# Reordered opening of an eight-core attention kernel: loads, warm-ups, slot transfers and query halves

### Which function is being tuned?

```python
# x: (16, 512, 128); 16 heads of 8; all float32
def attn(x, wq, wk, wv, wo):
    xq = rope((x @ wq.T).reshape(B, S, 16, 8)); xk = rope((x @ wk.T).reshape(B, S, 16, 8))
    xv = (x @ wv.T).reshape(B, S, 16, 8)
    probs = softmax(einsum('bqhd,bkhd->bhqk', xq, xk) / sqrt(8))
    return einsum('bhqk,bkhd->bqhd', probs, xv).reshape(B, S, 128) @ wo.T

def reference(x, wq, wk, wv, wo, weight):
    x = layernorm(x + attn(x, wq, wk, wv, wo))
    return layernorm(x + x @ sign(weight).T)
```

### What was edited?

SyncE loads the input, the table and then wk (wk came second on ScalarE's queue). TensorE has 9 full warm-ups and no more before the table, none between table and projections, and fewer light matmuls between the pieces behind them; joined weights, values and raw projections are in another order. SyncE sends stage 0's slots (high of both sides and low of the keys, 7 in all) before those of stage 1; ScalarE sends the key side's middle ones, GpSimd the query side's middle and low. GpSimd handles the query parts in halves, and its memsets come first. ScalarE copies w_x (`round_read(1)`) before the key side's middle parts and before its slots are sent. A round of the input's layers and three fillers move by a step or two.

```diff
--- before.py
+++ after.py
@@ -47,13 +47,13 @@
 LEAD = 9
 TURN = 3
 
-WARM, LIGHT_WARM, WARM_MORE, PAUSE = 11, 2, 2, 3
+WARM = 9
 LIGHT = P // 4
 
 
 Q_SIDE, K_SIDE = 0, 1
 HIGH, MIDDLE, LOW = 0, 1, 2
-PLACED_BY_SP, PLACED_BY_ACT, PLACED_BY_POOL = 6, 1, 5
+PLACED_BY_SP, PLACED_BY_ACT, PLACED_BY_POOL = 7, 2, 3
 PLACED_STAGES, SECOND_BY_SP, SECOND_BY_POOL = 2, 9, 3
 
 PIECES = [2, 1]
@@ -128,11 +128,11 @@
 
 W_ROUNDS, INPUT_ROUNDS = 3, TILES // 2 + 1
 ROUNDS = W_ROUNDS + INPUT_ROUNDS
-ROUNDS_AT = [-8, -7, -3]
+ROUNDS_AT = [-8, -7, -4]
 LATE_RAWS_AT = [-6, -5]
 
 
-FILLERS_AT = {-4: 1, -1: 1, 0: 2, 1: 2, 2: 2, 3: 2, 4: 2, 5: 2}
+FILLERS_AT = {-3: 1, -2: 2, 0: 2, 1: 2, 2: 2, 3: 2, 4: 2, 5: 2}
 
 ROPE_AT = [-9, -4]
 REST_AT = [-1, 7]
@@ -286,8 +286,8 @@
         turned = [[sem(f"turned_{n}{b}") for n in "qk"] for b in range(BATCH)]
         part_ready = [[[sem(f"part{n}_{side}{b}") for n in range(3)] for side in "qk"] for b in range(BATCH)]
         rest_ready = [[sem(f"rest_{n}{b}") for n in "qk"] for b in range(BATCH)]
-        v_full = sem("v_full")
-        v_read = sem("v_read")
+        v_full = [sem(f"v_full{b}") for b in range(BATCH)]
+        v_read = [sem(f"v_read{b}") for b in range(BATCH)]
         v_staged = sem("v_staged")
         setup_g = sem("setup_g")
         signs_g = sem("signs_g")
@@ -376,7 +376,7 @@
 
         def place(queue, m, side, part, done):
 
-            queue.wait_ge(part_ready[0][side][part], 1 if part == LOW and side == Q_SIDE else PIECES[0])
+            queue.wait_ge(part_ready[0][side][part], PIECES[0])
             rows = slice(GH * HD * m, GH * HD * (m + 1))
             for term in terms_of(side, part):
                 queue.dma_start(qk_slot[term:P:ROW_KINDS, m, side, :, :], parts[rows, 0, side, part, :]).then_inc(done, 16)
@@ -389,7 +389,7 @@
 
                 terms = terms_of(side, part)
                 step = terms[1] - terms[0] if len(terms) > 1 else 1
-                sp.wait_ge(part_ready[b][side][part], 1 if part == LOW and side == Q_SIDE else PIECES[b])
+                sp.wait_ge(part_ready[b][side][part], PIECES[b])
                 src = parts[:, b, side, part:part + 1, :].to_broadcast([P, len(terms), SEQ])
                 sp.dma_start(qk_scr[b, side, terms[0]:terms[-1] + 1:step].rearrange("t g h r u c -> (g h r u) t c"), src) \
                     .then_inc(spread_done[b][side][part], 16)
@@ -412,6 +412,7 @@
 
             sp.dma_start(x_all[:, 0, :], x_t[0]).then_inc(x_in[0], 16)
             sp.dma_start(table_rows[:, :], table.bitcast(bf16)).then_inc(table_in, 16)
+            sp.dma_start(wk[:, :, :], wk_t).then_inc(w_in[1], 16)
             sp.dma_start(ident[:, :], ident_in).then_inc(ident_done, 16)
             sp.dma_start(wf_in[:, :], wf).then_inc(wf_in_done, 16)
             sp.dma_start(wv[:, :], wv_t).then_inc(w_in[2], 16)
@@ -422,9 +423,10 @@
 
             sp.wait_ge(fills, 4)
             place(sp, 0, Q_SIDE, HIGH, gather_done[0])
+            place(sp, 0, K_SIDE, HIGH, gather_done[0])
+            place(sp, 0, K_SIDE, LOW, gather_done[0])
             sp.wait_ge(fills, 6)
             place(sp, 1, Q_SIDE, HIGH, gather_done[1])
-            place(sp, 0, K_SIDE, HIGH, gather_done[0])
             place(sp, 1, K_SIDE, HIGH, gather_done[1])
             place(sp, 1, K_SIDE, MIDDLE, gather_done[1])
             place(sp, 1, K_SIDE, LOW, gather_done[1])
@@ -493,7 +495,8 @@
                 if step >= SCORE_PAIRS:
                     pe.wait_ge(s_read, step - SCORE_PAIRS + 1)
                 elif step:
-                    pe.wait_ge(v_read, BATCH)
+                    for b in range(BATCH):
+                        pe.wait_ge(v_read[b], 1)
                 if u == 0 and c == 0:
                     if m == 0:
                         pe.wait_ge(placed_by_pool, PLACED_BY_POOL * 16)
@@ -605,7 +608,7 @@
             def values(b):
                 for t in range(TILES):
                     mm = pe.matmul(values_banks[b][:, P * t:P * t + P], x_all[:, b, P * t:P * t + P], wv[:, :], start=True, stop=True)
-                mm.then_inc(v_full, 1)
+                mm.then_inc(v_full[b], 1)
 
             def raw_projection(n):
                 side, swapped = divmod(n, 2)
@@ -621,39 +624,36 @@
 
             pe.wait_ge(warm_set, 1)
             warm_up(WARM)
-            light(LIGHT_WARM, 7)
             pe.wait_ge(table_in, 16)
             for swapped in range(2):
                 pe.matmul(banks[:, 3 + swapped, :], table_rows[:, SEQ + P * swapped:SEQ + P * swapped + P], table_rows[:, 0:SEQ],
                           start=True, stop=True).then_inc(table_full, 1)
-            warm_up(WARM_MORE)
             pe.wait_ge(x_in[0], 16)
             pe.wait_ge(w_in[Q_SIDE], 16)
             for swapped in range(2):
                 for n in range(PIECES[0]):
                     pe.matmul(projected(Q_SIDE, swapped, n)[0], wq[:, swapped, :], x_all[:, 0, piece(0, n)],
                               start=True, stop=True).then_inc(qk_full, 1)
-            light(PAUSE - 1, 7)
             pe.wait_ge(w_in[K_SIDE], 16)
             pe.wait_ge(table_read, 2)
             for swapped in range(2):
                 pe.matmul(banks[:, 2 + swapped, :], wk[:, swapped, :], x_all[:, 0, :], start=True, stop=True).then_inc(qk_full, 1)
-            pe.wait_ge(x_in[1], 16)
+            light(2, 7)
             pe.wait_ge(qk_read, 2 * PIECES[0])
+            join_weights(0)
             pe.wait_ge(w_in[2], 16)
-            join_weights(0)
-            join_weights(1)
-            light(PAUSE, 0)
             pe.wait_ge(qk_read, 3 * PIECES[0])
             values(0)
-            light(PAUSE, 0)
+            join_weights(1)
+            light(1, 0)
+            pe.wait_ge(x_in[1], 16)
             raw_projection(0)
-            light(PAUSE, 0)
+            light(1, 0)
             join_weights(2)
             raw_projection(1)
             pe.wait_ge(qk_read, 4 * PIECES[0])
             values(1)
-            light(2, 0)
+            light(1, 0)
 
             for at in range(-LEAD, TAIL_AT):
                 if (n := maxima_at(at)) is not None:
@@ -750,7 +750,6 @@
                     act.activation(probs[:, m % 2, c, u, h, :], next(shifted_banks), ACT.Exp, scale=SCALE).then_inc(p_ready, 1)
 
             act.dma_start(wq[:, :, :], wq_t).then_inc(w_in[0], 16)
-            act.dma_start(wk[:, :, :], wk_t).then_inc(w_in[1], 16)
 
             def high(b, side):
                 for n in range(PIECES[b]):
@@ -781,14 +780,14 @@
                 act.wait_ge(table_full, swapped + 1)
                 act.copy(cos_sin[:, swapped, :], banks[:, 3 + swapped, :]).then_inc(table_read, 1)
             high(0, Q_SIDE)
+            middle(0, Q_SIDE)
             round_read(0)
-            middle(0, Q_SIDE)
             high(0, K_SIDE)
+            round_read(1)
             middle(0, K_SIDE)
-            round_read(1)
+            act.wait_ge(fills, 4)
+            place(act, 0, K_SIDE, MIDDLE, placed_by_act)
             raw_copy(0)
-            act.wait_ge(fills, 4)
-            place(act, 0, K_SIDE, LOW, placed_by_act)
             round_read(2)
             raw_copy(1)
 
@@ -899,8 +898,8 @@
             minus_high(K_SIDE)
             low(K_SIDE)
             for b in range(BATCH):
-                dve.wait_ge(v_full, b + 1)
-                dve.tensor_copy(v_nat[:, b, :, :], values_banks[b].rearrange("p (t d) -> p t d", d=D)).then_inc(v_read, 1)
+                dve.wait_ge(v_full[b], 1)
+                dve.tensor_copy(v_nat[:, b, :, :], values_banks[b].rearrange("p (t d) -> p t d", d=D)).then_inc(v_read[b], 1)
 
             def reciprocals(o_rows, d, ts, done):
 
@@ -962,6 +961,13 @@
             pool.memset(warm[:, :].bitcast(fp32), 0.0).then_inc(warm_set, 1)
             pool.memset(minus_half[:, :], -0.5).then_inc(setup_g, 1)
             pool.memset(max_parts[:, :, :, :], 0.0).then_inc(setup_g, 1)
+            pool.memset(v_slot[:, :, :, :, :], 0.0).then_inc(setup_g, 1)
+            pool.memset(z[:, :, 2 * D:2 * D + 1], EPS * D ** 0.5).then_inc(setup_g, 1)
+            pool.memset(z_late[:, :, 2 * D:2 * D + 1], EPS * D ** 0.5).then_inc(setup_g, 1)
+            pool.wait_ge(setup_g, 5)
+            for n in range(V_SLOTS):
+                at = 16 * (n % 2) + HD
+                pool.memset(v_slot[:, n, :, :, at:at + 1], 1.0).then_inc(setup_g, 1)
             pool.wait_ge(ident_done, 16)
             pool.tensor_scalar(centre[:, :], ident[:, :], -1.0 / D, None, ALU.add).then_inc(signs_g, 1)
             pool.tensor_scalar(w_x[:, 1, :], ident[:, :], -1.0 / D, EPS ** 0.5, ALU.add, ALU.mult).then_inc(signs_g, 1)
@@ -976,7 +982,7 @@
             def minus_high(b, side):
                 pool.wait_ge(part_ready[b][side][HIGH], PIECES[b])
                 if b:
-                    pool.wait_ge(part_ready[0][side][LOW], PIECES[0] if side == K_SIDE else 1)
+                    pool.wait_ge(part_ready[0][side][LOW], PIECES[0])
```

(20 more changed lines are left out.)

### What does the profiler show before the change?

How to read it: one execution, slowest core, us unless ns; L and a number is a source line. 1 busy time by engine, 2 the same in 40 slices (tenths; PEclk the granted TensorE clock), 3 DMA queues, 4 the chain that set the end, 5 groups by cost and what they waited for, 6 DMA issues and landing times.

```text
span 120.9 us, 2425 instructions; the slowest of 8 cores (119.5 to 120.9 us)
## 1 busy us (share of the span) xinstructions
PE 113.2 (94%) x870; PEld 38.9 (32%) x870; DVE 93.8 (78%) x115; ACT 88.2 (73%) x185; POOL 42.0 (35%) x117
## 2 busy tenths in 40 slices
PE   6999899999999999998999999899999989999940
PEld 2254535523222232222322223322322232332530
DVE  6328953999999999998999999899899890350350
ACT  4032553353899999998899999889999888883451
POOL 1081799989620933310302112031030221006030
PEclk9999999999999999999999999999999999999997
DMA  3860144833865665942006006003200000000202
GB/s 89 216 234 0 43 98 109 220 57 116 157 168 148 213 179 119 238 110 76 7 5 170 14 5 167 14 5 104 75 5 11 3 5 5 1 5 0 87 0 87
DMA packets 10156, 10.18 MB, mean 84 GB/s; under 512 B 2300, under 2 KB 7712, under 8 KB 10144
## 3 DMA queue, kind: packets, MB, share of 16 engines
q1 hardware_dynamic: 9552, 9.46, 29.9%
q0 software_dynamic: 256, 0.26, 0.9%
q10 hardware_dynamic: 336, 0.30, 0.8%
HBM read 4.25 MB, written 4.72 MB: 74 GB/s over the span
## 4 chain that ended last, share of the span: by engine, by line
PE 83%; ACT 8%; DVE 5%; issue 1%; POOLq 1%; POOL 0%
PE banks L526 21%; PE banks L486 16%; PE banks L506 10%; PE banks L560 6%; PE banks L536 6%; ACT probs L750 5%; PE banks L603 4%; PE banks L619 4%; PE banks L614 3%; DVE neg_max L882 3%; PE banks L599 2%; PE banks L543 2%; PE banks L607 2%; PE banks L640 2%; PE banks L551 1%; PE banks L634 1%
## 5 line engine op out<-in xcount | busy, mean ns | idle before, releaser
L882 DVE TENSOR_REDUCE neg_max<-banks 128x2 f32<-128x1024 f32 x64 | 74.5, 1220 | 2.4 <-PE banks L506 2.2
L750 ACT ACTIVATE probs<-banks 128x512 f32<-128x512 f32 x128 | 68.4, 597 | 6.1 <-PE banks L486 4.1
L486 PE MATMUL banks<-qk_slot 64*128 64x512 bf16 x128 | 38.3, 382 | 1.3 <-ACT probs L750 1.3
L506 PE MATMUL banks<-qk_slot 64*128 64x512 bf16 x128 | 35.6, 382 | 0.3 <-DVE neg_max L882 0.2
L526 PE MATMUL banks<-probs,v_slot 128*32 128x256 f32 x400 | 31.3, 390 | 0.0
L1021 POOL CAST max_parts<-neg_max 128x8 bf16<-128x8 f32 x16 | 3.0, 189 | 48.6 <-DVE neg_max L882 48.5
L486 PEld LDWEIGHTS banks<-qk_slot 64*128 64x128 bf16 x128 | 8.7, 93 | 26.9 <-ACT probs L750 18.1
L526 PEld LDWEIGHTS banks<-probs,v_slot 128*32 128x32 f32 x400 | 8.2, 108 | 17.1 <-issue 9.7
L506 PEld LDWEIGHTS banks<-qk_slot 64*128 64x128 bf16 x128 | 6.8, 93 | 4.1 <-DVE neg_max L882 3.1
L536 PE MATMUL banks<-probs,v_slot 128*32 128x512 f32 x56 | 7.0, 601 | 0.0
L603 PE MATMUL banks<-warm 128*128 128x512 bf16 x13 | 5.5, 594 | 0.9 <-POOL warm L962 0.9
(11 more groups left out here) (95 smaller groups left out, 107.6 us busy)
## 6 DMA issues: line engine op xcount, KB each, us to landing
qk_slot<-qk_scr SPq DMA_DIRECT2D x12, 256.0 KB, 3.8
qk_scr<-parts SPq DMA_DIRECT2D x4, 384.0 KB, 4.4
qk_scr<-qk_slot SPq DMA_DIRECT2D x4, 256.0 KB, 4.2
qk_scr<-parts SPq DMA_DIRECT2D x4, 256.0 KB, 4.2
x_all<-x_t SPq DMA_DIRECT2D x2, 256.0 KB, 4.1
qk_scr<-parts SPq DMA_DIRECT2D x4, 128.0 KB, 3.9
qk_slot<-parts SPq DMA_DIRECT2D x15, 32.0 KB, 1.9
qk_slot<-parts POOLq DMA_DIRECT2D x8, 32.0 KB, 1.9
```

The lines of the kernel that those rows point to most:

```text
L486: pe.matmul(bank, qk_slot[rows, m, 1, u, P * c:P * c + P], qk_slot[rows, m, 0, u, :], start=True, stop=True).then_inc(t_full, 1)
L506: mm = pe.matmul(pair[:, h, :], qk_slot[rows, m, 0, u, P * c:P * c + P], qk_slot[rows, m, 1, u, :], start=True, stop=True)
L750: act.activation(probs[:, m % 2, c, u, h, :], next(shifted_banks), ACT.Exp, scale=SCALE).then_inc(p_ready, 1)
L882: dve.tensor_reduce(neg_max[:, n % 3, :, c], score_pair(step), AX.X, ALU.max, negate=True).then_inc(s_read, 1)
```

### How fast was the old version?

| | |
|---|---|
| time, median of 3 runs | 122.62 us (122.61 to 124.4) |
| the profiled execution | 122.74 us, span of its slowest core 120.9 us |
| PE busy in the span | 113.2 us (94%) |
| DVE busy | 93.8 us (78%) |
| ACT busy | 88.2 us (73%) |
| POOL busy | 42.0 us (35%) |
| busy from 12.00 to 20.30 us: PE, DVE, ACT, POOL | 7.95, 5.04, 4.14, 7.47 us |
| busy from 20.30 to 27.00 us: PE, DVE, ACT, POOL | 6.62, 6.43, 2.51, 6.18 us |

### Faster or slower?

Run time went up by 8.2%.

The changed kernel takes 133.66 us median (133.56 to 134.03) against 123.48 us (122.61 to 124.4) of the kernel before, measured together: ratio 1.0824, 95% interval 1.0638 to 1.1009. It is slower by 10 us where 2.7 us less were forecast. Single executions of the kernel before take either 122.3 to 123.0 us or 124.3 to 124.5 us, with a mean clock of 0.989 or more on every core wherever it is recorded, so its median (122.62, 122.93, 123.48 or 124.29 us) depends on how many of each a measurement holds.

A forecast was written before the change was run, and what follows sets the result against it. VectorE's back-to-back reductions and a nearly full TensorE follow the first score, held by TensorE's queue (16.9) and stage 0's slots (17.2): 2.9 us earlier, less 0.2, gives 2.7 us and 119.9 us, between 118.8 and 121.9.

The forecast's parts named there:

- The first of these terms: Between query and key projections: the key projections need no light pause, saving 0.53 us and starting near 8.1 instead of 10.02.
- The second: Behind the key projections: eight light matmuls fewer at 0.27 us save 2.2 us, part taken back as VectorE and ScalarE waits.
- adverse case: TensorE idles after nine warm-ups, its clock rises later, losing some 2.5 us; placement by SyncE costs 1 more: 123.4 us.
- forecast 17.4: End of the opening: the first score comes near 17.4 us instead of 20.29, 2.9 us earlier.
- TensorE's 16.9: TensorE's queue ahead of the first score: its earlier work would let it reach that score near 16.9 us.
- not at 6.3: Opening of TensorE's queue: query projections start near 6.3 us instead of 7.67, with the table there by about 5.6.
- the 3 us: Ahead of the first score: the opening was to get 2.9 us shorter.
- the step by which the rest of the kernel slides with the first score: Behind the first score: loop work almost unchanged, so the rest moves earlier with it, less 0.2 us for fillers and order.

### Why was the prediction wrong?

**The main cause.** The prediction was 119.9 us, 2.7 less than the 122.62 of before; the changed kernel takes 133.66 us, 10 more than the 123.48 of before that were measured beside it. The change puts the float32 query and key projections directly behind one another. In the kernel before, two light matmuls of no use to the result (32 by 32 weights, about 0.6 us) stand between them. Without them the granted TensorE clock falls to 0.81 between 10 and 11 us on the cores that fall, in every execution of the changed kernel on four to eight cores, and stays there to the end. Two kernels with this edit alone show it: the kernel before without these two matmuls takes 136.21 us instead of 122.93; the changed kernel with them takes 122.96 instead of 133.66.

**The step that failed.** The prediction counted light matmuls as filler, 0.27 us each, whose removal can only save: 0.53 us between the projections and 2.2 us behind them. The first of these terms had a price of over 10 us. The second was also miscounted: behind the key projections the change takes six light matmuls (11 to 5) and not eight, which at its own 0.27 us each is 1.6 us. The trace of before gave no sign of the price, as its clock stayed at 1.00 up to the last few microseconds; what could have been asked is why this queue has TensorE run matmuls of no use at 9.5 us, when it already runs at its high level.

**The clock risk was seen from the wrong end.** The prediction's adverse case was a clock that rises too late, since nine warm-ups end before the table is there; it priced that at 123.4 us. This does happen: on cores 0 and 7 of the changed kernel the query projections took 3.78 us instead of 1.99. But those cores end at 119.7 and 119.9 us, while the four cores that fell end at 131.6 to 132.0. In the traces of the changed kernel and of two variants of it with the projections unbroken, no pair of cores fell in which one had run these projections at the low level.

**How a lower clock becomes 11 us.** TensorE is busy for 94% of the span in both kernels, so the loop follows it, and the span of the slowest core goes from 120.9 to 132.0 us. Score matmuls went from 382 to 433 ns and TensorE's busy time from 113.2 to 124.7 us. VectorE's reduction kept its 1.22 us and waited instead, 10.1 us in place of 2.4.

**The level of 0.81.** On the fallen cores the column shows 0.81 in every stretch to the end of the loop. The Trainium skill, page "TensorE: Matmul & The Clock Gate", section "Seeing it yourself", describes a peak-current limiter that takes a die to 13/16 (81.2%) of the clock when several of its cores run dense matmuls, and holds it. The level, 0.81, and its staying agree with the traces. The scope does not: the page has the whole die fall, from the third busy core on; here pairs fell alone (with three light matmuls put ahead of the values in the changed kernel, cores 0 and 1 at 0.825 and 0.821 with cores 2 and 3 at 0.999 and 0.985, on the same die), and there the measurement decides. By that rule as it stands, every core would be low in the kernel before too, whose clock was 0.991 or more on all eight.

**What was right, and what was luck.** The opening got shorter: first score at 17.42 us on the slowest core (forecast 17.4, before 20.29), at 16.42 to 18.25 us on the four cores that kept their clock. On those four the slots came last and held TensorE for 0.3 to 0.5 us, as forecast (17.4 against TensorE's 16.9). That the slowest core met 17.4 so closely is luck: its query projections started at 5.42 us and not at 6.3, its matmuls from 10.3 us on ran at 0.81, and its first score waited for no slot. Core 6, which started as early and kept its clock, had it at 16.42.

**What the rest of the change was worth.** Not 2.7 us either. With the pause put back in, the ratio to before is 0.9997 (0.9964 to 1.003). The trace of that kernel, of an execution of 124.15 us, shows two takers of the 3 us. The slowest core counts, and some cores ran the query projections at the low level, 1.8 us longer: core 4 had its first score at 18.81 us and ended at 120.9, core 3 at 17.08 and ended at 118.5. Behind the first score, the shifted scores now wait for the row of maxima, for which in the kernel before no core waited more than 0.2 us in that stretch (up to 45 us): 0.7 us on six cores, and 1.8 us on cores 0 and 1, on which the clock then fell to 0.50 for a time (core 1: from 30 to 33 us). The chain of waits of core 1, whose span was 122.3 us, goes over this transfer:

```profile
26.85 2.91 DMA qk_slot<-max_t
29.81 0.47 PE banks L488
```

```profile
30.00:33.00 3.00, 3.00 (x12) 0.52 (x9) 1.38 (x3) 1.84 (x5) 1.36 (x3) 0.50 0.62 210
```

So the step by which the rest of the kernel slides with the first score held only in part: from first score to end core 3 of the kernel before took 100.6 us (20.3 to 120.9), core 3 of this one 101.4. That the round of the input's layers, moved a step earlier, causes this wait is an argument from the order of the queues and was not tried alone. With the pause and the long warm-up of before both put back, the kernel took 122.54 us, ratio 0.9872 (0.976 to 0.9985). But of the seven executions of before measured beside it five took about 124.3 us and two 122.57 and 122.69; against these two nothing is left of the gain. So a gain of the rest of the change is not shown.

**What stays open.** That a pair fell only with both cores at the high level was read from three traces and not tested; why it should be so, and whether work of other engines adds to the fall, no run shows. Nor does one show whether it matters that the projections are float32. A pause by idling, instead of light matmuls, was not tried.

### What carries over to other kernels?

Matmuls whose results nobody reads can be there to keep TensorE's clock from being lowered as well as to raise it; before taking any of them out, price it against the whole rest of the kernel at the lower clock, here 11 to 13 us for 0.5 us saved. When all cores run, read the granted clock of every core and not only of the slowest, and find the stretch in which it leaves 1.00: the cause lies ahead of it, as here, where the clock fell in the values' matmuls and pauses put directly ahead of them did not help. A gain in the opening is worth what the slowest core gets of it.

### What did the hardware show unexpectedly?

- Two float32 projections back to back (3.7 us) were followed, 0.5 to 1.9 us after their end, by a granted clock of 0.81 that lasted for the remaining 120 us or so; with 0.6 us of light matmuls between them no core fell to it in nine executions of ten of the changed kernel, nor in any of the kernel before.
- The clock fell in pairs: in every execution with recorded clocks the cores lowered to this level were whole pairs (0 and 1, 2 and 3, 4 and 5, 6 and 7), from one pair to all four.
- Three clocks can be told apart in these traces: 1.00, the 0.81 above, and the low level of 1.2 GHz, which shows as 0.50 from 30 to 33 us of one core of the changed kernel with the pause put back, but in the first 9 us only in durations (3.78 against 1.99 us), with the column at 1.00.
